# Narrow first products of a two-layer expert network: groups of four on four row groups of TensorE, or pairs on two

## Chip, cores and metric

The kernel runs on one core of a Trainium2 chip. The metric is the time of one execution on the device in microseconds (us), median over several runs; lower is better.

## What is computed

The input is 32 images of 16 x 16 tokens with 96 channels. Three residual blocks follow each other: windowed softmax attention behind a group norm, a linear attention behind a layer norm, and a mixture of four experts behind a layer norm. The change lies in the last one, whose core is

```python
scores = jnp.einsum('bsd,de->bse', x, gate_w) + gate_b        # 4 experts
probs = jax.nn.softmax(scores, axis=-1)                       # the two best are kept and renormed
h = gelu(jnp.einsum('bsd,edh->ebsh', x, w1) + b1)             # 96 -> 384, every expert
y = jnp.einsum('ebsh,ehd->ebsd', h, w2) + b2                  # 384 -> 96
out = jnp.einsum('bse,ebsd->bsd', masked, y)
```

All four experts are computed for all 8192 tokens and weighted by the mix, which is zero for two of them.

## The kernel before, in words

The program has two stages. The first (some 400 us) does both attentions in a software pipeline over 16 blocks of 512 tokens; the change doesn't touch it. The second is the expert stage: 16 tiles of 512 tokens (`FT = 512`, `NFT = 16`), and in each tile 12 chunks (`NE * CH`: 4 experts, 3 chunks of 128 hidden units each).

**The products.** Precision is kept by splitting each float32 operand into a rounded first part and a rest, and by summing three products (first x first, rest x first, first x rest). For the layer up, the contraction is 96 rows, so three products have 288 rows. They are folded into 128 + 128 + 32: `up_a` with `in_a` (L839), `up_b` with `in_b` (L840), each of 128 rows, and a rest of 32 rows, `up_c` with `in_c` (L831). Four chunks' rests lie in `up_c` on partitions 0-31, 32-63, 64-95 and 96-127, and `in_c` holds the same 32 rows of the input four times, so the four narrow products of four chunks use four different row groups of TensorE. Each chunk's up product is a sum in one bank of PSUM: the narrow product opens it (`start=True`), L839 adds, L840 closes it and signals `up_ready`. The layer down needs three products of 128 rows (L816, L817, L818) for each chunk.

**The order on TensorE** is written out by hand (`tile`): up of chunk n, then down of chunk n - 3 (`LAG = 3`), and so on; behind chunk 6 come the four transposes of the tile before (`final`, L930). The four narrow products are issued together, ahead of the up of chunks 0, 4 and 8 (`up_rests`). The first tile (`first_tile`) has the last steps of the linear attention of the last block between its chunks: `attn_times_proj`, `fold` (L792), `y1`, `h2_transpose` (L804), `gate`.

**Banks.** Chunks use four banks in turn; of every four, the first three are the same for all, and the fourth alternates between two (`up_bank`, `up_ps`). So the bank of chunk n is free when chunk n - 4 has been read, and for the fourth one when chunk n - 8 has been read.

**The readers.** ScalarE reads each bank twice, for the gelu (L1150) and for its rounded first part (L1151, signals `hidden_part1`). VectorE takes the difference (L1538, signals `hidden_part2`, for which the down product waits), mixes the experts (L1517, L1522) and adds the residual (L1529). The wait ahead of a group of four is

```python
                if quad or not is_first(t):
                    pe.wait_ge(hidden_part1, t * NE * CH + first - 1)
```

that is, until L1151 has been done for chunk `first - 2`. SyncE moves the parts of the input and stores the output; GpSimd does little in this stage.

Of the kernel before, what the change touches and what calls it, by code (L numbers as in the profile page):

```python
# [52 lines left out]
NE, HID = 4, 4 * C  # L53
CH = HID // 128
# [6 lines left out]
REST = C - 64  # L61
# [9 lines left out]
def build(nc, x, w0, b0, wp0, bp0, w1a, b1a, wp1, bp1, lk1, lv1, lk2, lv2, gw, gb, ew1, eb1, ew2, eb2, out):  # L71
    with ExitStack() as ctx:
        def sb(name, shape, dt=F32):
            return ctx.enter_context(nc.sbuf_tensor(name, shape, dt))

        def sem(name):
            return ctx.enter_context(nc.semaphore(name))
# [29 lines left out]
        up_c = sb("up_c", [128, QUADS, 128], F32R)  # L107
# [91 lines left out]
        in_c = [sb(f"in_c{u}", [128, FT], F32R) for u in range(2)]  # L199
# [160 lines left out]
        hidden_part1 = sem("hidden_part1")  # L360
# [17 lines left out]
        def is_first(t):  # L378
            return isinstance(t, int) and t == 0
# [5 lines left out]
        def up_bank(u, n):  # L385

            return up_ps[(u + n // 4) % 2][n % 4]
# [255 lines left out]
        def _(pe):  # L643
# [173 lines left out]
                pe.matmul(out, w_parts[1], x_parts[0], start=False, stop=False)  # L817
                return pe.matmul(out, w_parts[0], x_parts[1], start=False, stop=stop)  # L818

            def up_rests(t, k, u, quad):  # L820

                first = 4 * quad
                if quad == 0:
                    pe.wait_ge(in_packed[u], 16 * IN_MOVES * (k + 1))
                if is_first(t) and quad == 0:
                    pe.wait_ge(weight_part2, 3)
                if quad or not is_first(t):
                    pe.wait_ge(hidden_part1, t * NE * CH + first - 1)
                for r in range(4):
                    own = slice(r * REST, (r + 1) * REST)  # L830
                    pe.matmul(up_bank(u, first + r), up_c[own, quad, :], in_c[u][own, :], start=True, stop=False)  # L831

            def up(t, k, u, n):

                e, c = n // CH, n % CH
                if n % 4 == 0:
                    up_rests(t, k, u, n // 4)
                cols = slice(c * 128, (c + 1) * 128)
                pe.matmul(up_bank(u, n), up_a[:, e, cols], in_a[u][:, :], start=False, stop=False)  # L839
                pe.matmul(up_bank(u, n), up_b[:, e, cols], in_b[u][:, :], start=False, stop=True).then_inc(up_ready, 1)  # L840
# [98 lines left out]
            def first_tile():  # L939

                last_block = (NB // 2 - 1, 1)
                kv(*last_block, 1)
                for n in range(NE * CH):
                    up(0, 0, 0, n)
                    if n == 0:
                        attn_sum(*last_block)
                    if n == 1:
                        attn_times_proj(*last_block)
                        mix_transpose(0)
                    if n == 2:  # L950
                        fold(*last_block)
                    if n == 4:
                        y1(*last_block)
                    if n == 7:
                        h2_transpose(*last_block)
                    if n == 8:
                        gate(*last_block)
                    if n >= LAG:
                        down(0, n - LAG)

            def tile(t, k, u, second):

                for n in range(NE * CH):
                    up(t, k, u, n)
                    if n >= LAG:
                        down(t, n - LAG)
                    else:
                        down(t - 1, n - LAG + NE * CH)
                    if n == 6:
                        final(t - 1, 1 - u)  # L970
                    if n == 11 and second:
                        mix_transpose(1)
# [648 lines left out]
```

## Time and profile before

| what | value |
|---|---|
| median of 3 runs | 683.31 us (682.52 to 685.62) |
| the profiled execution | 688.57 us |
| its span in the profile | 686.8 us |
| mean granted clock of TensorE | 0.935 |
| busy: TensorE products / weight loads | 615.7 us (90%) / 453.3 us (66%) |
| busy: VectorE / ScalarE / GpSimd | 528.5 us (77%) / 491.0 us (71%) / 79.2 us (12%) |
| chain that ended last, by engine | TensorE 55%, VectorE 20%, issue 8%, DMA 5% |

The profiled execution lies 5.26 us above the median of the runs, and 1.8 us of it lie outside the span. "Busy" of TensorE is the time in which at least one product is on its way; products are pipelined, so that one of 0.39 us follows another every 0.23 us, and it is the distance of starts that tells the price of a product.

### The profile page before, as it was taken

Reading aid. Unit: us, or ns where it says so; the run is one execution under the profiler, and the core shown is the slowest. Engines: PE = TensorE matmul, PEld = TensorE weight load, DVE = VectorE, ACT = ScalarE, POOL = GpSimd, SP = SyncE. Lnnn points to the kernel's source line nnn. Section 1 sums busy time; section 2 is a strip of 40 time slices with the busy share of each in tenths; the row PEclk is TensorE's granted clock in tenths of the full one; section 3 lists DMA queues with packets and bytes.
Section 4 is the critical chain, followed back from the end, with each engine's and each line's share of the span. In section 5 each row is a group of like instructions: output and inputs, shape, how many; then the busy total and the mean of one; then the engine's idle time right before and its main releaser. Section 6 shows DMA issues by size and latency. Waiting matters only on the chain.

```text
span 686.8 us, 19911 instructions
## 1 busy us (share of the span) xinstructions
PE 615.7 (90%) x6885; PEld 453.3 (66%) x6885; DVE 528.5 (77%) x1383; ACT 491.0 (71%) x843; POOL 79.2 (12%) x132
## 2 busy tenths in 40 slices
PE   2468999899999999999989978999999999999995
PEld 1245677777777777778768765666666666666663
DVE  6574588588988888888855576888888888888885
ACT  1535577577777777777754356889888989899984
POOL 6000121022211122210111121300000000000000
PEclk9999699799999999999975559999999999999998
DMA  4756565545655556555530213333334333433430
GB/s 96 147 102 117 85 114 109 100 88 94 113 109 107 107 103 109 98 111 109 99 50 2 47 27 92 81 93 96 92 92 94 95 94 95 92 92 92 96 87 23
DMA packets 57596, 62.65 MB, mean 91 GB/s; under 512 B 37528, under 2 KB 48346, under 8 KB 56026
## 3 DMA queue, kind: packets, MB, share of 16 engines
q1 hardware_dynamic: 57562, 62.21, 44.5%
q8 instruction: 19, 0.31, 0.2%
q14 instruction: 15, 0.12, 0.1%
HBM read 40.02 MB, written 12.71 MB: 77 GB/s over the span
## 4 chain that ended last, share of the span: by engine, by line
PE 55%; DVE 20%; issue 8%; DMA 5%; SPq 5%; ACT 4%; POOLq 1%; POOL 1%; DVEq 1%; ACTq 0%
PE ps L839 6%; PE ps L816 5%; PE ps L840 5%; SPq L407 5%; PE ps L818 5%; PE ps L817 5%; DMA k_split<-parts_dram 4%; PE ps L771 4%; PE ps L831 3%; PE ps L688 2%; DVE neg_max L1230 2%; PE ps L726 2%; PE ps L709 2%; PE ps L665 2%; DVE hidden_part L1538 2%
## 5 line engine op out<-in xcount | busy, mean ns | idle before, releaser
L1538 DVE TENSOR_TENSOR hidden_part<-hidden,hidden_part 128x512 fp32r<-128x512 f32 x192 | 128.6, 688 | 45.1 <-ACT hidden_part L1151 37.3
L1150 ACT ACTIVATE hidden<-ps,up_bias 128x512 f32<-128x512 f32 x192 | 132.5, 690 | 30.1 <-PE ps L840 30.1
L1151 ACT ACTIVATE hidden_part<-ps,up_bias 128x512 fp32r<-128x512 f32 x192 | 131.3, 684 | 0.0
L839 PE MATMUL ps<-in_a,up_a 128*128 128x512 f32 x192 | 83.6, 436 | 0.0
L816 PE MATMUL ps<-hidden_part,down_part 128*96 128x512 f32 x192 | 76.8, 400 | 1.8 <-DVE hidden_part L1538 1.7
L1230 DVE TENSOR_REDUCE neg_max<-ps 128x12 f32<-128x768 f32 x64 | 61.0, 953 | 20.0 <-PE ps L688 18.5
L840 PE MATMUL ps<-in_b,up_b 128*128 128x512 f32 x192 | 76.1, 396 | 0.0
L818 PE MATMUL ps<-hidden_part,down_part 128*96 128x512 f32 x192 | 76.0, 396 | 0.0
L817 PE MATMUL ps<-hidden_part,down_part 128*96 128x512 f32 x192 | 75.4, 393 | 0.0
L1032 ACT ACTIVATE probs<-ps 128x768 f32<-128x768 f32 x64 | 51.5, 805 | 32.6 <-PE ps L709 32.6
L1024 ACT ACTIVATE q_packed<-ps 24x768 bf16<-24x768 bf16 x64 | 51.4, 803 | 13.3 <-PE ps L697 11.2
L839 PEld LDWEIGHTS ps<-in_a,up_a 128*128 128x128 f32 x192 | 36.5, 190 | 20.7 <-issue 12.1
L726 PEld LDWEIGHTS ps<-probs,v_heads 128*32 128x32 f32 x1536 | 34.9, 120 | 20.1 <-issue 14.1
L726 PE MATMUL ps<-probs,v_heads 128*32 128x64 f32 x1536 | 42.9, 237 | 4.2 <-ACT probs L1032 2.5
L688 PE MATMUL ps<-k_split,q_packed 96*64 96x128 bf16 x768 | 37.7, 240 | 9.0 <-DMA k_split<-parts_dram 5.9
L816 PEld LDWEIGHTS ps<-hidden_part,down_part 128*96 128x96 f32 x192 | 31.1, 162 | 15.6 <-issue 4.4
L688 PEld LDWEIGHTS ps<-k_split,q_packed 96*64 96x64 bf16 x768 | 26.4, 120 | 22.6 <-issue 15.2
L709 PE MATMUL ps<-q_packed,k_split 120*64 120x64 bf16 x1536 | 39.4, 205 | 1.5 <-issue 1.5
L840 PEld LDWEIGHTS ps<-in_b,up_b 128*128 128x128 f32 x192 | 36.7, 191 | 5.6
L818 PEld LDWEIGHTS ps<-hidden_part,down_part 128*96 128x96 f32 x192 | 31.0, 162 | 13.5
L817 PEld LDWEIGHTS ps<-hidden_part,down_part 128*96 128x96 f32 x192 | 31.1, 162 | 12.1
L1216 DVE TENSOR_TENSOR rest_room<-ps,parts_room 96x512 f32<-96x512 f32 x32 | 21.8, 680 | 22.4 <-ACT parts_room L1005 22.4
(168 smaller groups left out, 1158.8 us busy)
## 6 DMA issues: line engine op xcount, KB each, us to landing
mix_rows<-mix_dram SPq DMA_DIRECT2D x16, 768.0 KB, 5.4
parts_dram<-parts_room SPq DMA_DIRECT2D x32, 288.0 KB, 2.6
q_packed<-parts_dram SPq DMA_DIRECT2D x96, 96.0 KB
k_split<-parts_dram SPq DMA_DIRECT2D x192, 48.0 KB
in_c<-in_a SPq DMA_DIRECT2D x64, 64.0 KB, 4.5
x_in<-in_x SPq DMA_DIRECT2D x64, 48.0 KB, 4.6
x_res<-in_x SPq DMA_DIRECT2D x64, 48.0 KB, 4.3
out<-out_sb SPq DMA_DIRECT2D x64, 48.0 KB, 2.0
```

What stands on the lines that cost most here:

```text
L688: last = pe.matmul(s_ps[w2 * T:(w2 + 1) * T, hp // 3, 2 * (hp % 3):2 * (hp % 3) + 2, :], q_packed[u][0:KROWS, hp, w * T:(w + 1) * T], k_sp ...
L709: last = pe.matmul(pT_ps[odd * T:(odd + 1) * T, hp // 3, at:at + T], k_split[u][:, odd, hp, w, :], q_packed[u][:, hp, w * T:(w + 1) * T], ...
L726: last = pe.matmul(o_ps[g * VW:(g + 1) * VW, r * NIT + at:r * NIT + at + T], v_heads[u][:, w, hp, :], probs[p % 2][:, hp, w2 * T:(w2 + 1) ...
L816: pe.matmul(out, w_parts[0], x_parts[0], start=start, stop=False)
L817: pe.matmul(out, w_parts[1], x_parts[0], start=False, stop=False)
L818: return pe.matmul(out, w_parts[0], x_parts[1], start=False, stop=stop)
L839: pe.matmul(up_bank(u, n), up_a[:, e, cols], in_a[u][:, :], start=False, stop=False)
L840: pe.matmul(up_bank(u, n), up_b[:, e, cols], in_b[u][:, :], start=False, stop=True).then_inc(up_ready, 1)
L1150: act.activation(hidden[n % 4][:, :], up_bank(u, n), ACT.Gelu, bias=bias).then_inc(hidden_ready, 1)
L1151: act.activation(hidden_parts[n % 4][0][:, :], up_bank(u, n), ACT.Gelu, bias=bias)\
L1230: dve.tensor_reduce(neg_max[:, :].rearrange("p (b h) -> p b h", b=2), s_ps, AX.X, ALU.max, negate=True)\
L1538: dve.tensor_tensor(hidden_parts[n % 4][1][:, :], hidden[n % 4][:, :], hidden_parts[n % 4][0][:, :].bitcast(F32), ALU.subtract).then_inc(h ...
```

## The change

`up_rests` is called ahead of every second chunk and issues two narrow products, those of chunks n and n + 1, on row groups 0 and 1 (n = 0, 4, 8) or 2 and 3 (n = 2, 6, 10). The data, the banks, the weights and the sums stay. The wait ahead of them is for `hidden_part1` of chunk n - 3 where n is a multiple of 4, and of chunk n - 4 otherwise.

```diff
-            def up_rests(t, k, u, quad):
+            def up_rests(t, k, u, n):
 
-                first = 4 * quad
-                if quad == 0:
+                if n == 0:
                     pe.wait_ge(in_packed[u], 16 * IN_MOVES * (k + 1))
-                if is_first(t) and quad == 0:
+                if is_first(t) and n == 0:
                     pe.wait_ge(weight_part2, 3)
-                if quad or not is_first(t):
-                    pe.wait_ge(hidden_part1, t * NE * CH + first - 1)
-                for r in range(4):
-                    own = slice(r * REST, (r + 1) * REST)
-                    pe.matmul(up_bank(u, first + r), up_c[own, quad, :], in_c[u][own, :], start=True, stop=False)
+                before = n - 2 if n % 4 == 0 else n - 3
+                if not is_first(t) or before > 0:
+                    pe.wait_ge(hidden_part1, t * NE * CH + before)
+                for m in (n, n + 1):
+                    own = slice(m % 4 * REST, (m % 4 + 1) * REST)
+                    pe.matmul(up_bank(u, m), up_c[own, m // 4, :], in_c[u][own, :], start=True, stop=False)
 
             def up(t, k, u, n):
 
                 e, c = n // CH, n % CH
-                if n % 4 == 0:
-                    up_rests(t, k, u, n // 4)
+                if n % 2 == 0:
+                    up_rests(t, k, u, n)
```

On TensorE, in a tile inside the loop, chunks 4 to 6 read before as follows (`in_c`, `up_c`: the narrow rows; `in_a`, `in_b`: the two full parts; `hidden_part`, `down_part`: the layer down).

```order
572 L831 MATMUL ps<-in_c,up_c 128x512 [waits hidden_part1]
573 L831 MATMUL ps<-in_c,up_c 128x512 x3
574 L839 MATMUL ps<-in_a,up_a 128x512
575 L840 MATMUL ps<-in_b,up_b 128x512
576 L916 REGISTER_ALU
577 L816 MATMUL ps<-hidden_part_1,down_part 96x512 [waits hidden_part2]
578 L817 MATMUL ps<-hidden_part_1,down_part 96x512
579 L818 MATMUL ps<-hidden_part_1,down_part 96x512
580 L839 MATMUL ps<-in_a,up_a 128x512
581 L840 MATMUL ps<-in_b,up_b 128x512
582 L816 MATMUL ps<-hidden_part_2,down_part 96x512 [waits hidden_part2]
```

With the change (its lines are numbered 2 higher) a pair of L833 stands where the group of four stood. The rows from the down products of chunk 1 on, behind which come the up of chunk 5, the down of chunk 2 and the second pair, now read:

```order
590 L816 MATMUL ps<-hidden_part_1,down_part 96x512 [waits hidden_part2]
591 L817 MATMUL ps<-hidden_part_1,down_part 96x512
592 L818 MATMUL ps<-hidden_part_1,down_part 96x512
593 L841 MATMUL ps<-in_a,up_a 128x512
594 L842 MATMUL ps<-in_b,up_b 128x512
595 L918 REGISTER_ALU
596 L816 MATMUL ps<-hidden_part_2,down_part 96x512 [waits hidden_part2]
597 L817 MATMUL ps<-hidden_part_2,down_part 96x512
598 L818 MATMUL ps<-hidden_part_2,down_part 96x512
599 L833 MATMUL ps<-in_c,up_c 128x512 [waits hidden_part1]
600 L833 MATMUL ps<-in_c,up_c 128x512
601 L841 MATMUL ps<-in_a,up_a 128x512
```

Nothing moved but narrow products: where a tile had three groups of four, it has six of two.

On TensorE in the first tile, round the up of the third chunk (L937 is a transpose of the mix, L792 the step `fold`), the difference of the two orders reads:

```order
-L937 MATMUL ps<-ident,parts_room 128x128
-L839 MATMUL ps<-in_a,up_a 128x512
-L840 MATMUL ps<-in_b,up_b 128x512
+L939 MATMUL ps<-ident,parts_room 128x128
+L833 MATMUL ps<-in_c,up_c 128x512 x2
+L841 MATMUL ps<-in_a,up_a 128x512
+L842 MATMUL ps<-in_b,up_b 128x512
 L792 MATMUL ps<-attn_proj,wq1T 97x192
```

The pair of chunks 2 and 3 stands ahead of `fold` there. The instructions of ScalarE, VectorE, GpSimd and SyncE stay as they were.

## Rows read from the trace of the kernel before

**Rows 1.** The page's slices: clock granted to TensorE, in tenths of full speed.

```profile
PEclk9999699799999999999975559999999999999998
```

**Rows 2.** Windows: busy us (and count) of TensorE, its loads, VectorE, ScalarE, GpSimd; clock, DMA.

```profile
460.00:480.00 20.00, 20.00 (x94) 13.75 (x93) 16.23 (x25) 18.24 (x31) 0.00 (x0) 1.00 0.46 109
```

**Rows 3.** Lines from 400 to 680 us: busy us, mean ns of one, idle before them.

```profile
L1150 ACT ACTIVATE hidden<-ps,up_bias 128x512 f32<-128x512 f32 x192 | 132.5, 690 | 30.1 <-PE ps L840 30.1
L839 PE MATMUL ps<-in_a,up_a 128*128 128x512 f32 x192 | 83.6, 436 | 0.0
...
L831 PE MATMUL ps<-in_c,up_c 32*128 32x512 f32 x192 | 24.8, 505 | 0.1
```

**Rows 4.** Timeline round a group of four: start us, duration us, engine, line.

```profile
561.50 0.69 ACT L1151 ACTIVATE hidden_part<-ps,up_bias 128x512 fp32r<-128x512 f32 x1
...
562.11 0.39 PE L817 MATMUL ps<-hidden_part,down_part 128*96 128x512 f32 x1
...
562.34 0.40 PE L818 MATMUL ps<-hidden_part,down_part 128*96 128x512 f32 x1
562.66 0.19 PEld L831 LDWEIGHTS ps<-in_c,up_c 32*128 32x128 f32 x4 [0.39 <-issue]
562.66 0.51 PE L831 MATMUL ps<-in_c,up_c 32*128 32x512 f32 x4
...
563.10 0.50 PE L839 MATMUL ps<-in_a,up_a 128*128 128x512 f32 x1
...
563.44 0.39 PE L840 MATMUL ps<-in_b,up_b 128*128 128x512 f32 x1
...
563.67 0.39 PE L816 MATMUL ps<-hidden_part,down_part 128*96 128x512 f32 x1
```

**Rows 5.** Timeline round the next group, and the start of the one behind it.

```profile
566.85 0.68 ACT L1151 ACTIVATE hidden_part<-ps,up_bias 128x512 fp32r<-128x512 f32 x1
...
567.60 0.40 PE L818 MATMUL ps<-hidden_part,down_part 128*96 128x512 f32 x1
567.93 0.19 PEld L831 LDWEIGHTS ps<-in_c,up_c 32*128 32x128 f32 x4 [0.39 <-ACT hidden_part L1151]
...
573.55 0.51 PE L831 MATMUL ps<-in_c,up_c 32*128 32x512 f32 x4
```

**Rows 6.** Waits from 450 to 670 us: us in total, times, longest.

```profile
ACT hidden L1150 <- PE ps L840: 22.6, 46, 2.6
PEld ps L831 <- issue: 12.9, 33, 0.4
...
PEld ps L831 <- ACT hidden_part L1151: 2.7, 7, 0.4
...
PE ps L816 <- DVE hidden_part L1538: 0.9, 5, 0.2
```

**Rows 7.** Timeline of TensorE: the transposes of 96 rows behind a product of 128.

```profile
669.53 0.39 PE L818 MATMUL ps<-hidden_part,down_part 128*96 128x512 f32 x1
669.76 0.49 PE L930 MATMUL ps<-ident,y_acc 96*128 96x96 f32 x4
```

**Rows 8.** Timeline of TensorE in the first tile.

```profile
409.53 0.74 PE L839 MATMUL ps<-in_a,up_a 128*128 128x512 f32 x1
...
410.67 0.57 PE L792 MATMUL ps<-attn_proj,wq1T 96*97 96x192 f32 x2 [0.18 <-ACT attn_proj L1065]
...
417.41 0.39 PE L840 MATMUL ps<-in_b,up_b 128*128 128x512 f32 x1
420.15 0.96 PE L804 MATMUL ps<-ident,h 128*96 128x128 f32 x4 [2.35 <-DVE h L1315]
...
421.33 0.63 PE L817 MATMUL ps<-hidden_part,down_part 128*96 128x512 f32 x1
421.75 0.63 PE L818 MATMUL ps<-hidden_part,down_part 128*96 128x512 f32 x1
422.31 0.80 PE L831 MATMUL ps<-in_c,up_c 32*128 32x512 f32 x4
...
423.64 0.45 PE L840 MATMUL ps<-in_b,up_b 128*128 128x512 f32 x1
```

## The prediction

> **What bounds the kernel now.** I read the slices first, then the windows, the lines, the timeline at single groups of four, and the waits. The granted clock [rows 1] is full over nearly all of the expert stage, so the prices of products can be compared within it. In a steady stretch of 20 us TensorE is busy for all 20.00 us, ScalarE for 18.24 and VectorE for 16.23 [rows 2]; the other windows of this kind between 460 and 660 us read the same. The waits say the same from the other side [rows 6]: ScalarE waits 22.6 us for L840, while TensorE's products wait for VectorE 0.9 us in all. So in the expert stage the end is set by how densely TensorE's own instructions follow each other, and whatever lengthens its queue lengthens the run.
>
> **The price of a product and of a group.** A full product costs the distance to the next start: 562.11 to 562.34 and 563.44 to 563.67 [rows 4], 0.23 us. The group of four is read from the product ahead of it to the second one behind it: 562.34 to 563.44, 1.10 us. Without the group these would be two ordinary distances, 0.46 us. **A group of four costs 0.64 us.** The three pieces are 0.32 us (L818 to the group), 0.44 us (group to L839) and 0.34 us (L839 to L840), where each ordinary piece is 0.23. Of the 0.64 us the stream itself is worth 0.23; the other 0.41 us is what it costs to go from products of 128 rows to products of 32 rows and back: about 0.09 ahead of the group, and 0.32 in the group and behind it. The weight loads show why: the load for the group starts at 562.66 together with its products, 0.39 us idle before it, and is not drawn ahead under the product before, as ordinary loads are. The four run side by side: 192 products of 505 ns each on average give only 24.8 us of busy time [rows 3], which is 48 groups of 0.517 us. The price thus hardly depends on how many products stand in the group; it is paid once for each switch there and back.
>
> The 48 groups are 16 tiles x 3. The 36 that start between 460 and 660 us repeat one pattern, 5.27 us apart, or about 5.63 us where L930's transposes lie between: 562.66 to 567.93 and to 573.55 [rows 4, 5]. 20 full products at 0.23 us make 4.61 us, and 4.61 + 0.64 = 5.25, so the distance is explained by TensorE alone, to 0.02 us.
>
> **What the change adds.** The number of narrow products stays at 192, of weight loads too. Groups become 96: six to a tile, of two products each. The full products, the steps of ScalarE, VectorE and SyncE, and all DMAs are the same and in the same order. So the change adds 48 groups, and takes away two products each from 48 that exist, which by the overlap above is worth nothing I can count (four starts in one row of 0.51 us).
>
> The price of a pair is not in the trace. **Lower bound:** 0.23 us, one ordinary distance, as if the switch were free; this is what L930 shows, 96-row transposes that start 0.23 us behind L818 [rows 7]. **Upper bound, side by side:** 0.64 us. **Upper bound, one behind the other:** 0.64 + 0.23 = 0.87 us. I take 0.64, since the pair has the same shape, 32 rows by 128 columns, as the group of four, and differs in number alone; the 96-row transposes don't have it. TensorE has no idle time ahead of the places where the added pairs stand (chunks 2, 6 and 10), since the queue there is a run of full products at 0.23 us.
>
> - 15 tiles x 3 added pairs, and the one ahead of chunk 10 in the first tile: 46 x 0.64 = 29.4 us.
> - First tile, chunk 2: it stands ahead of the L839 at 409.53, where products are slower [rows 8]. The group behind 421.75 took 1.89 us to the start of L840 at 423.64, against two distances of 0.42 us (421.33 to 421.75): about 1.0 us. Of this the 0.18 us wait of L792 for ScalarE hides some: +0.8 us.
> - First tile, chunk 6: between it and L804 at 420.15 TensorE idles 2.35 us for VectorE's normalised rows [rows 8], and that chain started from products ahead of chunk 6. The pair takes 0.64 us of the idle time: 0. Were this cover gone, it would be 0.64 us more.
> - Waits: 0.9 us of idle time ahead of L816 in the steady tiles [rows 6] can go, as VectorE gets more time between chunks: -0.9 us.
>
> Sum: 29.4 + 0.8 + 0 - 0.9 = **+29.3 us**.
>
> **The looser wait is worth nothing.** The group of four waits for L1151 of two chunks back. Seven times its weight load was released by ScalarE, 2.7 us in all [rows 6]; that looks like a stall that the change removes, as a pair at chunk n waits for chunk n - 3 or n - 4. But the distance to the group is the same where ScalarE had finished long before (L1151 from 561.50, done 562.19, L818 at 562.34, group at 562.66: 0.32 us) and where it was named (L1151 566.85 to 567.53, L818 at 567.60, group at 567.93: 0.33 us) [rows 4, 5]. Both waits end within the 0.32 us that the switch takes anyway. What is late next is the same switch. Behind a pair TensorE's queue holds L839, the up of the chunk and its down products; ScalarE receives its chunks later by 0.64 us per pair and has that time to spare, as its 18.24 of 20 us shows. A group of ScalarE's steps that has more slack then lets in the next tile's input part earlier than needed; nobody waits for that.
>
> The Trainium skill, page "TensorE: Matmul & The Clock Gate", section "Measured speedup vs the span model", gives 3.07 times the rate for four products of 32 rows packed on four row groups. By that figure a group would cost 4/3.07 of an ordinary distance, an estimate of 0.30 us, and 48 more of them an estimate of +14 us. The trace disagrees here: 0.64 us, measured with the switch on both sides, and the trace decides.
>
> **The rivals.**
>
> *The group's own time alone is added.* If a second, third switch within a tile were cheap (the array left in a state that takes narrow products sooner), an added pair would pay its stream and a little for the load. The one part of the switch that lies ahead of the group is 0.09 us; with the stream's 0.23 that is 0.32 us: 48 x 0.32 = +15.4 us, 698.7. The estimate from the Trainium skill's page above, with its 3.07, lies close to that. Against it: both groups looked at, and the pattern that the rest repeat, pay the way back too. Chance 0.03.
>
> *Price by the number of products.* If each narrow product carried 0.16 us (0.64 / 4), two pairs would cost as much as one group of four: 0, 683.3. For it: weight loads and products are as many as before. Against: they overlap in full [rows 3]. Chance 0.03.
>
> *Faster: the weight load of a pair goes ahead.* The load of a group waits for `hidden_part1` and never starts early. If that wait, and not the change of shape, were what keeps it from being drawn under the product before, then a wait that was met long ago (chunk n - 4) would let it go, and a pair would cost an ordinary distance as L930 does: 2 x 0.23 - 0.64 = -0.18 us per four chunks, 48 x -0.18 = -8.5 us, 674.8. The point where it decides is a pair price of 0.32 us: below it the change gains. For it: seven named waits [rows 6]. Against: the 33 groups whose load was named as held by issue alone, where the wait had been met, show the same gap. Chance 0.03.
>
> *Two products of a pair run one behind the other.* Then each of 96 pairs costs 0.87 us: 96 x 0.87 - 48 x 0.64 = +52.8 us, 736. Against: four of them start together now. Chance 0.03.
>
> *The clock.* More and longer gaps between streams could make the chip grant the lower of its two levels in places, as round 420 us (distances of 0.42 us behind the idle 2.35 us, [rows 8]). The added gaps are 0.1 us each. Chance 0.02, and then above 720.
>
> That the change doesn't do what it says I leave out: the order of TensorE's instructions shows the six pairs per tile.
>
> **How the numbers follow.** The profiled execution took 688.57 us; with +29.3 it would be 717.9. It stands 5.26 us above the median of the runs, 683.31 us, with the same expert stage to be expected in each; the forecast for a median is 683.31 + 29.3 = **712.6 us**. Chance 0.86. Its own range: a price of 0.55 to 0.67 us for the added pair (+25 to +31), plus 2 to 5 us for how executions differ: 706 to 719. The range 705 to 719 leaves out only the rivals, 0.14 together. A measurement of this kernel can tell about 0.5%, 3.4 us, from no change. Faster by more than that: 0.03. Within: 0.03. Slower: 0.94.
>
> **What would show it.** Groups of L833 of two in the timeline, 96 of them, each 1.10 us from the L818 ahead of it to the L842 behind it; distances of 0.32, 0.44 and 0.34 us; the tile longer by 1.9 us (5.27 + 5.27 + 5.63 = 16.2 before, 18.1 after); ScalarE's wait for L842 up by some 25 us; about 0.5 us as the busy time of a pair, so 96 x 0.5 = 49 us for L833. Wrong would be: a pair of 0.3 us or less, a distance of 0.23 us ahead of a pair, a load of L833 that starts well before its product, or a wait of TensorE for ScalarE that has gone along with part of the 0.32 us.

## The result, and the profile after

The change makes the kernel slower: 707.57 us as the median of 10 runs (698.15 to 713.81), against 683.66 us for the kernel before in its 10 runs (676.11 to 690.04). The ratio is 1.0335, 95% interval 1.0275 to 1.0395, which is +22.9 us (+18.8 to +27.0). Ratios, here and below, compare only the fast executions of each kernel, those within 1.5% of its fastest, and so differ a little from the ratios of the medians. The profiled execution took 709.47 us, its span is 707.7 us.

The timeline of TensorE at an added pair in a steady tile (start us, duration us, engine, line; L833 is the narrow product, L841 and L842 are the two full ones):

```profile
570.84 0.40 PE L816 MATMUL ps<-hidden_part,down_part 128*96 128x512 f32 x1
571.08 0.39 PE L817 MATMUL ps<-hidden_part,down_part 128*96 128x512 f32 x1
571.30 0.40 PE L818 MATMUL ps<-hidden_part,down_part 128*96 128x512 f32 x1
571.63 0.50 PE L833 MATMUL ps<-in_c,up_c 32*128 32x512 f32 x2
572.05 0.50 PE L841 MATMUL ps<-in_a,up_a 128*128 128x512 f32 x1
572.39 0.39 PE L842 MATMUL ps<-in_b,up_b 128*128 128x512 f32 x1
```

From L818 to the second product behind the pair: 572.39 - 571.30 = 1.09 us, where the group of four takes 1.10 [rows 4]. The pieces are 0.33, 0.42 and 0.34 us. Two products cost as much as four, to about 0.01 us.

The page's lines answer in the same way. L831 was busy 24.8 us in 192 products [rows 3]; the same 192 products are now busy for twice as long, since they overlap two by two:

```profile
L1152 ACT ACTIVATE hidden<-ps,up_bias 128x512 f32<-128x512 f32 x192 | 132.2, 689 | 49.4 <-PE ps L842 49.2
L841 PE MATMUL ps<-in_a,up_a 128*128 128x512 f32 x192 | 88.0, 458 | 0.0
L833 PE MATMUL ps<-in_c,up_c 32*128 32x512 f32 x192 | 48.1, 497 | 0.0
```

ScalarE's steps take as long as before and wait 49.4 us in place of 30.1 for the product that closes a bank [rows 3]: +19.3 us, where the prediction had some 25. In the window that was shown of before, its busy time fell from 18.24 to 16.54 us and TensorE stayed full [rows 2]:

```profile
460.00:480.00 20.00, 20.00 (x86) 12.33 (x85) 15.53 (x24) 16.54 (x29) 0.00 (x0) 1.00 0.39 90
```

**Where the time went.** I take the expert stage from the first to the last start of the product that closes an up bank (L840 before, L842 after). The views of these two lines give it in their last column but one:

```profile
L840 PE MATMUL ps<-in_b,up_b x192: 389/393/628, 406.0 to 675.6; 128*128 128x512 f32 x192
```

```profile
L842 PE MATMUL ps<-in_b,up_b x192: 388/392/628, 404.0 to 696.5; 128*128 128x512 f32 x192
```

That is 269.6 us before and 292.5 us after: +22.9 us. The prediction had +29.3 us, and the time by tile shows what is missing:

| part (starts of the closing product) | before | after | difference | forecast |
|---|---|---|---|---|
| tile 0 | 23.83 | 23.18 | -0.65 | +1.4 |
| tile 1 | 19.25 | 19.22 | -0.03 | +1.9 |
| tile 2 | 16.15 | 18.04 | +1.89 | +1.9 |
| tiles 3 to 14, 12 tiles | 196.04 | 215.86 | +19.8 | +23.0, less 0.9 for waits |
| tile 15, to its last chunk | 14.37 | 16.20 | +1.8 | +1.9 |

Six us are thus missing in three places: tile 0, tile 1, and 2.3 us in the twelve steady tiles. Tile 2 shows the price in full: 1.89 us for three added pairs.

In tile 1 TensorE waits for VectorE, which there also computes the second part of the mix. The timeline of before:

```profile
438.92 0.40 PE L840 MATMUL ps<-in_b,up_b 128*128 128x512 f32 x1
439.64 0.48 PE L816 MATMUL ps<-hidden_part,down_part 128*96 128x512 f32 x1 [0.33 <-DVE hidden_part L1538]
...
447.93 0.30 PE L937 MATMUL ps<-ident,parts_room 128*128 128x128 f32 x1 [1.13 <-DVE out_sb L1529]
448.30 0.51 PE L831 MATMUL ps<-in_c,up_c 32*128 32x512 f32 x4
```

and of after, where only the last of four such waits is left, and is shorter:

```profile
445.29 0.30 PE L939 MATMUL ps<-ident,parts_room 128*128 128x128 f32 x1 [0.78 <-DVE out_sb L1531]
445.63 0.50 PE L833 MATMUL ps<-in_c,up_c 32*128 32x512 f32 x2
```

L840 to L816 is 0.72 us at 439.64, 0.49 us over an ordinary distance, though the view names only 0.33 us of it as idle. For the rest the product before is, by its duration of 0.40 us, still on its way.

In the steady tiles the wait is one in every second tile. This is the timeline of before, with VectorE's rows:

```profile
513.36 0.50 PE L831 MATMUL ps<-in_c,up_c 32*128 32x512 f32 x4
...
515.94 0.69 DVE L1522 TENSOR_TENSOR y_acc<-y_acc,y_scaled 96x512 f32<-96x512 f32 x1
...
517.33 1.89 DVE L1538 TENSOR_TENSOR hidden_part<-hidden,hidden_part 128x512 fp32r<-128x512 f32 x3 [0.70 <-ACT hidden_part L1151]
...
517.60 0.39 PE L840 MATMUL ps<-in_b,up_b 128*128 128x512 f32 x1
...
518.16 0.46 PE L816 MATMUL ps<-hidden_part,down_part 128*96 128x512 f32 x1 [0.17 <-DVE hidden_part L1538]
...
518.46 0.39 PE L817 MATMUL ps<-hidden_part,down_part 128*96 128x512 f32 x1
...
519.02 0.51 PE L831 MATMUL ps<-in_c,up_c 32*128 32x512 f32 x4
```

VectorE idles 0.70 us between two tiles; L816 comes 0.56 us behind L840 and L817 0.30 us behind that, together 0.40 us over two ordinary distances. The two groups round it start 5.66 us apart, with no transposes between them, where 5.27 us are due. It occurs five times, in tiles 4, 6, 8, 10 and 12. After the change no product waits so in these tiles.

### The profile page after: what moved, and what is told of

It reads as the page before. It is cut to its first block, busy times and chain, and to the rows that moved or that the text cites. A ratio compares the mean times of both kernels' runs of the same rounds, so it can differ in the third digit from the quotient of the medians.

```text
span 707.7 us, 19925 instructions
## 1 busy us (share of the span) xinstructions
PE 641.4 (91%) x6885; PEld 457.4 (65%) x6885; DVE 531.6 (75%) x1383; ACT 495.3 (70%) x843; POOL 79.2 (11%) x132
## 4 chain that ended last, share of the span: by engine, by line
PE 60%; DVE 17%; issue 7%; SPq 5%; DMA 5%; ACT 3%; POOLq 1%; DVEq 0%; POOL 0%; ACTq 0%
PE ps L841 8%; PE ps L842 6%; PE ps L818 6%; PE ps L816 6%; PE ps L817 6%; PE ps L833 5%; SPq L407 5%; DMA k_split<-parts_dram 4%; PE ps L771 4%; DVE neg_max L1232 2%; PE ps L726 2%; PE ps L688 2%; PE ps L665 2%; PE ps L781 2%; PE ps L709 2%
## 5 line engine op out<-in xcount | busy, mean ns | idle before, releaser
L1540 DVE TENSOR_TENSOR hidden_part<-hidden,hidden_part 128x512 fp32r<-128x512 f32 x192 | 130.8, 691 | 64.9 <-ACT hidden_part L1153 52.2
L1152 ACT ACTIVATE hidden<-ps,up_bias 128x512 f32<-128x512 f32 x192 | 132.2, 689 | 49.4 <-PE ps L842 49.2
L841 PE MATMUL ps<-in_a,up_a 128*128 128x512 f32 x192 | 88.0, 458 | 0.0
L842 PE MATMUL ps<-in_b,up_b 128*128 128x512 f32 x192 | 76.0, 396 | 0.0
L818 PE MATMUL ps<-hidden_part,down_part 128*96 128x512 f32 x192 | 75.8, 395 | 0.0
L816 PE MATMUL ps<-hidden_part,down_part 128*96 128x512 f32 x192 | 75.8, 395 | 0.0
L817 PE MATMUL ps<-hidden_part,down_part 128*96 128x512 f32 x192 | 75.1, 391 | 0.0
L841 PEld LDWEIGHTS ps<-in_a,up_a 128*128 128x128 f32 x192 | 36.2, 188 | 28.8 <-issue 23.4
L833 PE MATMUL ps<-in_c,up_c 32*128 32x512 f32 x192 | 48.1, 497 | 0.0
L833 PEld LDWEIGHTS ps<-in_c,up_c 32*128 32x128 f32 x192 | 17.9, 183 | 37.2 <-issue 27.1
L818 PEld LDWEIGHTS ps<-hidden_part,down_part 128*96 128x96 f32 x192 | 30.9, 161 | 13.6
L817 PEld LDWEIGHTS ps<-hidden_part,down_part 128*96 128x96 f32 x192 | 31.0, 161 | 13.1
```

Of the source, the lines that this page charges most:

```text
L816: pe.matmul(out, w_parts[0], x_parts[0], start=start, stop=False)
L833: pe.matmul(up_bank(u, m), up_c[own, m // 4, :], in_c[u][own, :], start=True, stop=False)
L1152: act.activation(hidden[n % 4][:, :], up_bank(u, n), ACT.Gelu, bias=bias).then_inc(hidden_ready, 1)
L1540: dve.tensor_tensor(hidden_parts[n % 4][1][:, :], hidden[n % 4][:, :], hidden_parts[n % 4][0][:, :].bitcast(F32), ALU.subtract).then_inc(h ...
```

## The experiments

Eleven runs follow, of nine new kernels; run 7 repeats run 1, and run 8 repeats the change. "Stage" is the expert stage as above, from each profile; "tile" is the mean of tiles 3 to 14 (before 269.6 and 16.34 us, after 292.5 and 17.99).

**1. Groups of one, ahead of every chunk.**

```diff
-                before = n - 2 if n % 4 == 0 else n - 3
+                before = n - 3
-                for m in (n, n + 1):
+                for m in (n,):
...
-                if n % 2 == 0:
-                    up_rests(t, k, u, n)
+                up_rests(t, k, u, n)
```

> Groups of one narrow product ahead of every chunk (12 switches of shape per tile; the products stay 192). Theory A (a price per switch there and back, about 0.62 us, whatever the number in the group): 192 x 0.62 - 48 x 0.64 = +88 us on before, less some 6 us of waits of before that it covers: +82, about 766 us, ratio 1.12, and each group 1.07 to 1.09 us from the L818 ahead of it to the second full product behind it. Theory B (a price per narrow product, 0.16 us): no change from before, 684 us.

Measured: the profiled execution took 765.9 us, stage 357.6, tile 21.66. A steady group of one:

```profile
472.51 0.40 PE L818 MATMUL ps<-hidden_part,down_part 128*96 128x512 f32 x1
472.83 0.50 PE L833 MATMUL ps<-in_c,up_c 32*128 32x512 f32 x1
473.26 0.50 PE L840 MATMUL ps<-in_a,up_a 128*128 128x512 f32 x1
473.60 0.39 PE L841 MATMUL ps<-in_b,up_b 128*128 128x512 f32 x1
```

1.09 us again, with one product. The tile grew by 5.32 us for nine more groups; with the 0.19 us of waits per tile that before had (run 5) that is 0.61 us each. Price by product is out.

That the total came out at the expected 766 us is luck. The stage grew by 88.0 us and not by 82: tile 0 took 34.39 us, 10.6 more than before, where nine groups at 0.61 us make 5.5. TensorE was granted half its clock (0.50) for the first 25.8 us of the stage; in the profile of before it was back at 1.00 after 4.1 us, and low once more for 3.4 us [rows 8]. And this execution reached the stage 10.2 us sooner than that of before (395.7 against 406.0 us). Three further executions without a profile took 829 to 851 us, which theory A doesn't give; see run 7.

**2. Groups at the places of before, with two products of four.** The narrow products of chunks 2 and 3 of every four are left out of the computation.

```diff
-                for r in range(4):
+                for r in range(2):
...
-                pe.matmul(up_bank(u, n), up_a[:, e, cols], in_a[u][:, :], start=False, stop=False)
+                pe.matmul(up_bank(u, n), up_a[:, e, cols], in_a[u][:, :], start=n % 4 > 1, stop=False)
```

> Groups at the places of before, but with the first two products of the four only; chunks 2 and 3 of every four lose their narrow product, which is left out of the computation. Theory A (price per switch): as before, 683 us, within 1 us; a group 1.09 us wide. Theory B (price per product): 96 x 0.16 = 15 us less, 668 us.

Measured: stage 269.3 us against 269.6, tile 16.31 against 16.34. 694.0 us as the median of 4, ratio 1.020 (1.009 to 1.031), so not the 15 us less of theory B. That these executions are slower than before by 2% isn't explained by the stage, which in the one that was profiled is as long as before; that one took 687.8 us beside 688.6. The cause stays open. Half the products can go for nothing; the number of groups is what counts.

**3. Products of 128 rows, no change of shape.** A new tensor `up_p` holds each chunk's 32 rows at their place and zeros elsewhere. Each chunk's product is issued alone, ahead of its up; the line replaces the loop over the pair.

```diff
+                pe.matmul(up_bank(u, n), up_p[:, n, :], in_c[u][:, :], start=True, stop=False)
```

> Every narrow product is made one of 128 rows, by weights that are zero outside the chunk's own 32 rows, issued alone ahead of its chunk: 12 per tile, no change of shape. Theory A (the change of shape costs): 192 x 0.23 = 44.2 us in place of 48 x 0.64 = 30.6, +13.6 on before, less up to 6 us of waits that it covers: +8 to +13 us, 692 to 697 us, so faster than the pairs; distances of 0.23 us throughout. Theory C (any interruption of the order costs its 0.4 us, whatever the shape): 192 x 0.63 - 30.6, about +85 us.

Measured: stage 279.7 us, +10.1 on before; tile 17.05, +0.71. The stage is within the 8 to 13 us that theory A gave, the time isn't: 700.5 us, where 692 to 697 were expected. The ratio is 1.029 (1.020 to 1.038), some 20 us and so twice what the stage shows. VectorE's added setup (36.8 to some 40 us) takes about 3 us outside the stage; whether it lengthens the run, and where the rest comes from, wasn't shown. The timeline shows twelve products where the pairs had six groups, with no gap ahead:

```profile
563.20 0.39 PE L818 MATMUL ps<-hidden_part,down_part 128*96 128x512 f32 x1
563.43 0.40 PE L819 MATMUL ps<-hidden_part,down_part 128*96 128x512 f32 x1
563.66 0.39 PE L832 MATMUL ps<-in_c,up_p 128*128 128x512 f32 x1
563.89 0.40 PE L839 MATMUL ps<-in_a,up_a 128*128 128x512 f32 x1
```

An interruption with a full product (L832) costs 0.23 us, one with a narrow product 0.63. So theory C falls: what costs is the change between products of 128 and of 32 rows. Beyond the prediction, by this stage's time full products beat pairs (279.7 against 292.5 us), though they occupy the whole array for a quarter of the rows; they don't beat fours.

**4. Pairs with the tight wait.**

```diff
-                before = n - 2 if n % 4 == 0 else n - 3
+                before = n - 1
```

> The pairs of the change with a wait as tight as that of before (for hidden_part1 of chunk n - 2). Theory A: the wait ends within the 0.33 us that the switch takes; time as the change, 706 us, within 2 us. Rival D (the looser wait gave back the 6 us by which the change came out cheaper than 29 us): some 6 us more than the change, 712 us.

Measured: stage 292.2 us, tile 17.98, as the change (292.5 and 17.99). The median of 4 was 712.1 us, ratio 1.049 (1.039 to 1.058), near rival D's number and not the 706 us of theory A, but the change itself spread over 698 to 714 us, and runs 2, 3 and 4, all on one chip, each took 10 us or more beyond what their stages give. By the stage D falls: the looser wait gave nothing back there.

**5 and 6. VectorE's loop over tiles written out**, with fours and with pairs.

```diff
-            with dve.Fori(1, NFT // 2 - 1) as k:
+            for k in range(1, NFT // 2 - 1):
```

> Before, with VectorE's loop over tiles written out, so that it has no loop edge; groups of four stay. Theory A' (part of the missing 6 us are stalls of TensorE of 0.4 us in every second tile of before, when VectorE comes late from its loop edge): the distances of 0.56 us from L840 to L816 in tiles 4 to 12 go, 5 x 0.40 = -2.0 us in the expert stage (269.6 to 267.6 us from the first to the last L840), about 682 us. Rival (the stalls come from the order of VectorE's steps in the tile): unchanged.

> The change, with VectorE's loop over tiles written out. Theory A': pairs had covered the stall already, so the expert stage stays 292.5 us within 0.3. Rival: -2 us here too.

Measured with fours: stage 265.8 us, tile 16.15 us against 16.34. No distance over 0.26 us is left between L840 and L816 in these tiles; where VectorE idled 0.70 us behind L1522, the next L1538 now follows at once:

```profile
514.48 0.69 DVE L1522 TENSOR_TENSOR y_acc<-y_acc,y_scaled 96x512 f32<-96x512 f32 x1
...
515.21 1.31 DVE L1538 TENSOR_TENSOR hidden_part<-hidden,hidden_part 128x512 fp32r<-128x512 f32 x2
```

12 x 0.19 = 2.3 us of the stage's 3.8 us are this; 1.5 us are tile 0 (22.36 against 23.83 us), see below. With pairs: stage 292.5 us, tile 17.98, unchanged. So the loop's edge on VectorE made the wait, though the row of before names ScalarE's L1151 as what ended it, and pairs had covered it. In time, fours written out took 682.2 us beside 680.4 for before, ratio 1.006 (1.002 to 1.011): a gain of 2 us in the stage isn't seen there. Pairs written out: 707.4, ratio 1.043 (1.038 to 1.048).

**7. Groups of one again, on another chip; 8. the change again.**

> Groups of one once more, for the runs of 829 to 851 us that stood beside a profiled one of 766 us. Theory A with the clock: in some executions TensorE is granted 1.2 GHz far into the expert stage, where products are 0.42 us apart, which shows if this profile catches one; without the clock's part 766 us. If it is not the clock, tiles at the full clock would be longer than 21.66 us.

> The change itself, beside the others on one chip. Theory A: expert stage 292.5 us, +23 us on before, 3.3%; equal to e6.

Measured: groups of one took 770.9 and 765.4 us, tile 21.71. The granted clock was again 0.50 for the first 26.4 us of the stage, and tile 0 took 34.65 us. The 829 to 851 us didn't return, and no profile holds such an execution, but their mean granted clocks are on record:

| execution of run 1 | mean granted clock | at the lower level, estimate | time over the profiled one |
|---|---|---|---|
| profiled, 765.9 us | 0.948 | 79 us | |
| 843.9 us | 0.843 | 264 us | 78 us |
| 850.7 us | 0.832 | 285 us | 85 us |
| 828.8 us | 0.863 | 227 us | 63 us |

The estimate takes the clock as either full or half, as it was in the profile's rows. The added time at half speed could cost up to half its length, 93, 103 and 74 us in the same order, so the lower clock goes along with the longer times and is large enough to explain them. What brought it down, and in which part of the program, stays open.

The change: 708.1 us, ratio 1.037 (1.029 to 1.044), stage 292.2.

**9 and 10. The second part of the mix spread over tiles 1 to 4**, with fours and with pairs, VectorE's loop written out. The transpose and the store of that mix move to tile 4, for which the first two rounds of TensorE's and SyncE's loops are written out as well.

```diff
-                gate_steps = {3: gate_softmax, 4: gate_compare, 6: gate_rank, 7: gate_shares}
+                gate_steps = {1: gate_softmax, 2: gate_compare, 3: gate_rank, 4: gate_shares}
...
-                    if second and n in gate_steps:
-                        gate_steps[n](1)
+                    if n == 7 and t in gate_steps:
+                        gate_steps[t](1)
```

> Groups of four; VectorE's four blocks of steps for the second part of the mix, which stand all in tile 1, are spread over tiles 1 to 4 (the transpose and the store of that mix follow in tile 4), and VectorE's loop is written out. Theory E: tile 1 takes 19.2 us with fours and with pairs alike because TensorE waits for VectorE there (1.5 us at three L816, 1.5 us at the transpose L937); with the steps spread, tile 1 falls from 19.2 to some 16.5 us, tiles 2 to 4 stay within 0.4 us of 16.15, and the expert stage falls by 4 to 5 us against before: 677 to 680 us where before has 682. Rival: the 19.2 us come from GpSimd's power or from the clock, then tile 1 stays.

> The same with pairs. Theory E: tile 1 now shows the price of the pairs that was hidden there: 16.5 + 1.9 = 18.4 us; against e9 the expert stage is longer by the full 48 x 0.62 = 30 us less what the first tile hides (some 1 us): +28 to +29 us, where the change was +23 against before.

Measured with fours: tile 1 takes 16.15 us in place of 19.25, stage 265.3 us. Tile 4 takes 17.04 us and misses the 0.4 us round 16.15 that were expected: the transpose that moved there waits for VectorE. With pairs: tile 1 takes 18.03 us, stage 291.3. The starts of the first groups of tiles 1 and 2 with fours, then with pairs:

```profile
427.07 0.51 PE L837 MATMUL ps<-in_c,up_c 32*128 32x512 f32 x4
...
443.23 0.50 PE L837 MATMUL ps<-in_c,up_c 32*128 32x512 f32 x4
```

```profile
416.07 0.50 PE L839 MATMUL ps<-in_c,up_c 32*128 32x512 f32 x2
...
434.12 0.50 PE L839 MATMUL ps<-in_c,up_c 32*128 32x512 f32 x2
```

16.16 and 18.05 us: the 1.9 us that the pairs should cost in tile 1, and didn't, are there once VectorE no longer sets the time. The stages differ by 26.1 us, not by the 28 to 29 that were expected. Tile 0 is 23.83 us with fours and 23.04 with pairs, where 22.36 us with fours (run 5) would make it 27.6; and in tile 4, where fours wait for the transpose, pairs take 18.26 us, only 1.2 us more. In time: fours spread took 679.6 us beside 683.8 for before, but the ratio is 1.001 (0.996 to 1.006), so a gain isn't shown, though the stage is 4.3 us shorter. Pairs spread: 702.0, ratio 1.035 (1.024 to 1.045).

**11. No narrow products**, which are left out of the computation.

```diff
-                for r in range(4):
-                    own = slice(r * REST, (r + 1) * REST)
-                    pe.matmul(up_bank(u, first + r), up_c[own, quad, :], in_c[u][own, :], start=True, stop=False)
```

> Before without the narrow products, which are left out of the computation. If TensorE stayed the bound: -48 x 0.64 = -30.6 us. Theory A: TensorE would need 14.2 us a tile, ScalarE some 14.5 us, so the slack ends: tiles of 14.5 to 15 us and 25 us less than before at most, about 660 us.

Measured: 668.5 us, ratio 0.988 (0.974 to 1.002), stage 250.4, tile 15.10, just over the 14.5 to 15 us that were expected. The tile falls by 1.24 us and not by 3 x 0.64 = 1.9. In a window of it ScalarE is the fuller engine, and TensorE no longer at 20.00:

```profile
500.00:520.00 20.00, 19.26 (x86) 13.61 (x85) 17.90 (x29) 19.43 (x34) 0.00 (x0) 1.00 0.39 92
```

So a group's price is paid in full when it is added, and here only two thirds of it are won when it is removed. What bounds the tile then isn't one engine that this run shows: ScalarE has 0.57 us to spare in the window, and TensorE starts L816 late behind chunk 3, where it waits for VectorE (0.5 to 1.1 us from the closing product in tiles 3 to 13, the longer ones in every second tile, at the edge of VectorE's loop).

## Why the prediction held, and where it missed

**The bound** was right: TensorE's queue sets the expert stage, and in tile 2 the price comes through in full. But the windows between 460 and 660 us do not all read as the one shown. Five of the ten have 19.82 or 19.83 us in place of 20.00, for instance

```profile
500.00:520.00 20.00, 19.83 (x93) 12.98 (x92) 16.70 (x27) 18.51 (x32) 0.00 (x0) 1.00 0.37 86
```

which is the wait at 518.16 us above.

**The price of a pair** was taken as that of a group of four, 0.64 us, because shape and not number should set it. Measured: 1.09 - 0.46 = 0.63 us for two products and for one, 0.64 for four. The rival by number fell with runs 1 and 2. The rival in which the added group pays only its stream and the way in (0.32 us), and with it the Trainium skill's factor 3.07 ("TensorE: Matmul & The Clock Gate", section "Measured speedup vs the span model") as a price here, fell with the row of the pair.

The Trainium skill, page "TensorEngine Tiling (Array Packing)", section "Key Properties", says that changing the tiling mode, and not just the tile, drains the engine. The trace agrees in the cost: 0.63 us for a lone narrow product against 0.23 us for a full one in the same place (runs 1 and 3). No row shows the draining itself.

**The looser wait** was put at nothing, and by the stage of run 4 it is nothing.

**Faster by an early weight load** fell: the pair's load idles 0.39 us before it as the group's did, with a wait met long ago or not. (Its sum had a slip: 48 x 0.18 is 8.6 us, not 8.5.)

**First tile, chunk 6**, put at nothing since TensorE idles ahead of L804: that idle time fell from 2.35 [rows 8] to 1.73 us, so the pair went into it.

```profile
418.35 0.65 PE L804 MATMUL ps<-ident,h 128*96 128x128 f32 x4 [1.73 <-DVE h L1317]
```

**The clock** as a rival fell for pairs: in the profile after, it is granted in full from 408.1 us, 4.1 us into the stage, to the end of the stage. With groups of one (runs 1 and 7) it stayed at half for the first 26 us of the stage, so the rival wasn't an empty one.

**The step that failed** is the last term, "Waits: -0.9 us", with the sentence that TensorE has no idle time ahead of the added pairs. The waits of TensorE for VectorE that the pairs covered were worth 4.3 us, 2.3 in the steady tiles and about 2 of the 3.1 in tile 1. Three errors made it 0.9. The view of waits from 450 to 670 us left out tile 1, which lies before 450. From 403 to 450 us the same view has these two, all four waits in tile 1:

```profile
PE ps L937 <- DVE out_sb L1529: 1.1, 1, 1.1
...
PE ps L816 <- DVE hidden_part L1538: 0.8, 3, 0.3
```

Then, such a view counts only the time in which no product is on its way, 0.17 us a time in the steady tiles, where the distance of starts shows 0.40; I had priced groups by distances and waits by idle time. And the pattern of the groups was read too coarsely: of the distances taken as "about 5.63 us where L930's transposes lie between", five are 5.66 to 5.68 us with no transposes between, that is 5.27 us and the delay. Of the missing 6.4 us the waits are 3.4 us; about 1 us is the price, as pairs cost some 0.01 to 0.02 us less than 0.64, the added ones and those that took the place of fours; the rest is tile 0.

**Tile 0** was forecast at +1.4 us and came out at -0.65. With fours it took 22.36 us in one profile (run 5) and 23.83 or 23.84 in three (before, runs 2 and 9); with pairs 22.96 to 23.34 in five. Two things are in this.

The first is the clock, about 1.5 us. In the profile of before, a second stretch at the lower clock follows the idle 2.35 us, with distances of 0.42 us [rows 8]; after the change the same place runs at full clock, 0.23 us apart, and so it does in run 5. That pairs prevent the stretch, by shortening the idle time, isn't shown: runs 5 and 11, without pairs, idle as long there (2.35 and 2.33 us), and no stretch follows.

The second is the term of +0.8 us for the pair ahead of chunk 2. From the closing product of chunk 1 to that of chunk 3 it is 2.91 us with fours in all four profiles, and 2.90 to 3.28 us with pairs in five: the pair cost 0.0 to 0.4 us. TensorE was late there for ScalarE. In the profile of before, L792 starts at 410.67 [rows 8], 0.57 us behind this product:

```profile
410.10 0.39 PE L840 MATMUL ps<-in_b,up_b 128*128 128x512 f32 x1
```

That is 0.34 us over an ordinary distance, of which the prediction took off the 0.18 us of idle time; in run 5 it is 0.68 us over. After the change L792 follows at 0.23 us. Against run 5 the pairs cost 0.6 to 1.0 us in this tile, of which 0.64 is the pair ahead of chunk 10.

The forecast's time of 712.6 us was 5 us high for these reasons. That the measured 707.6 us lies in its range is in part luck: the price that the range allowed for an added pair, 0.55 to 0.67 us, gave +25 to +31 us, and +22.9 lies below that; it was the 2 to 5 us for how executions differ that took it in.

## What to carry to other kernels

A row-packed group of narrow products is priced by the switch into and out of its shape (here 0.4 us on top of one stream), so fill every row group before switching, and compare with padding to full rows, which needs no switch: three padded products cost about one group. Before adding work to the bounding engine, add up how late its products start in every tile, by the distances of starts and not by the idle times of the wait view, since those delays swallow the first part of what is added. Removing the same work gave back less here, as other engines are close behind.

## What was not expected of the hardware

- One, two or four narrow products side by side take 1.09, 1.09 and 1.10 us between the same neighbours; the second to fourth are all but free.
- The edge of VectorE's loop over tiles costs it 0.70 us once in two tiles, which reached TensorE as 0.40 us; written out it is gone, and the whole run is not measurably faster.
- Single groups took 766 us with the profile and 829 to 851 us in three executions without it on one chip, and 765 and 771 us on another. The mean granted clock was 0.83 to 0.86 in the long ones and 0.95 or 0.96 in the others; what brought it down stays open.
- Executions of one kernel spread by 2 to 3% (676 to 690 us for before), while the expert stage of the pairs repeats within 0.4 us (292.2 to 292.5 in four profiles: after, runs 4, 6 and 8). Much of the spread lies ahead of the stage: the thirteen profiles reach it at 393.8 to 408.2 us, though the instructions up to there are the same in all but run 3. For differences below 1% the stage's time in the profile told what the medians could not.
